# Self-attention's batch-wide products cut into one-bank pieces between its score steps, and two stage ends reordered

**Profiler page.** One profiled execution on the slowest core, in us unless ns is written; L12 is line 12 of the kernel. 1 busy time (PEld: TensorE's weight loads), 2 busy tenths in 40 slices (PEclk: granted clock), 3 DMA queues, 4 the chain that ended last, 5 costly groups with the idle time before them and its releaser, 6 DMA issues. The chain is left out here.

```text
span 2857.1 us, 42475 instructions
## 1 busy us (share of the span) xinstructions
PE 2468.0 (86%) x12659; PEld 1431.0 (50%) x12675; DVE 1589.7 (56%) x3152; ACT 1285.8 (45%) x2527; POOL 1327.9 (46%) x2202
## 2 busy tenths in 40 slices
PE   7997998999986757898898889869986983999997
PEld 4554666666644533334333343335553662666664
DVE  5884664655547755675656656368874755112211
ACT  4663444434536742554555555626663441222221
POOL 3665661344457741223324224225787323566663
PEclk9998999999998987999999999989997985999999
DMA  4001000000100003131221121010003141222222
GB/s 130 5 1 63 0 0 1 1 1 1 45 0 15 0 30 94 29 84 44 62 63 44 51 56 56 5 45 17 15 1 133 52 155 56 43 45 47 45 44 30
DMA packets 85041, 115.08 MB, mean 40 GB/s; under 512 B 13880, under 2 KB 64160, under 8 KB 83072
## 3 DMA queue, kind: packets, MB, share of 16 engines
q1 hardware_dynamic: 67936, 93.93, 10.8%
q0 software_dynamic: 16928, 18.93, 4.2%
HBM read 77.92 MB, written 34.64 MB: 39 GB/s over the span
## 5 line engine op out<-in xcount | busy, mean ns | idle before, releaser
L3111 ACT ACTIVATE L2S_pT<-L2S_t_ps 128x512 f32<-128x512 f32 (+3 forms) x768 | 351.0, 490 | 264.1 <-PE L2S_t_ps L2992 252.2
L3200 DVE TENSOR_REDUCE L2S_mx<-L2S_s_ps 128x1 f32<-128x768 f32 (+7 forms) x384 | 346.0, 951 | 85.8 <-PE L2S_s_ps L2975 83.0
L3314 POOL TENSOR_SCALAR_AFFINE_SELECT L2S_pT<-L2S_pT 128x128 f32<-128x128 f32 x512 | 150.2, 307 | 470.3 <-ACT L2S_pT L3111 463.7
L2992 PE MATMUL L2S_t_ps<-L2S_q,L2S_k 98*128 98x512 bf16 (+3 forms) x768 | 245.3, 340 | 49.2 <-ACT L2S_pT L3111 40.1
L2974 PE MATMUL L2S_s_ps<-L2S_k,L2S_q 96*128 96x512 bf16 (+3 forms) x768 | 202.8, 337 | 46.8 <-DVE L2S_mx L3200 36.2
L622 POOL TENSOR_TENSOR L_prob<-L_prob,L_rc 128x616 f32<-128x616 f32 x64 | 82.2, 1285 | 231.5 <-DVE L_rc L555 231.5
L3682 DVE TENSOR_TENSOR L3B_h<-L3B_si,L3B_u_ps 128x512 f32<-128x512 f32 x71 | 48.8, 687 | 237.3 <-PE L3B_u_ps L3625 220.1
L3599 POOL DMA_INDIRECT out<-L3B_y,L3F_rows x71 | 114.8, 1617 | 132.7 <-DVE L3B_y L3688 120.2
L2992 PEld LDWEIGHTS L2S_t_ps<-L2S_q,L2S_k 98*128 98x128 bf16 x768 | 72.1, 99 | 207.5 <-ACT L2S_pT L3111 152.6
L3009 PE MATMUL L2S_o_ps<-L2S_pT,L2S_v 128*32 128x512 f32 (+3 forms) x1536 | 174.8, 531 | 0.3
L319 PE MATMUL L_scores<-weights,L_xT 128*128 128x308 f32 x512 | 143.1, 423 | 2.2 <-ACT L_xT L442 1.6
(11 more groups left out here) (493 smaller groups left out, 5680.7 us busy)
## 6 DMA issues: line engine op xcount, KB each, us to landing
qk_parts<-L2S_part SPq DMA_DIRECT2D x96, 128.0 KB, 2.3
L2S_q<-qk_parts SPq DMA_DIRECT2D x32, 192.0 KB, 3.3
L2S_k<-qk_parts SPq DMA_DIRECT2D x32, 192.0 KB, 3.3
L2S_q<-qk_parts SPq DMA_DIRECT2D x32, 128.0 KB, 3.0
L2S_k<-qk_parts SPq DMA_DIRECT2D x32, 128.0 KB, 3.0
self_attended<-weights SPq DMA_DIRECT2D x4, 1024.0 KB, 3.9
L_xn<-self_attended SPq DMA_DIRECT2D x8, 512.0 KB, 3.5
L3F_w<-in_L_gu SPq DMA_DIRECT2D x8, 512.0 KB, 7.2
```

Source lines behind the costliest of these rows:

```text
L2992: nc.tensor.matmul(o[:, lo:512], k6[:, q % 2, j, kt * P:(kt + 1) * P], q6[:, q % 2, j, c * 512 + lo:(c + 1) * 512], start=True, stop=True) ...
L3111: nc.scalar.activation(pT[:, st % SLOTS, j, lo:512], t_ps[j % 2][:, lo:512], ACT.Exp, scale=SK).then_inc(s["exp_done"], 1)
L3200: nc.vector.tensor_reduce(dst, src, AX.X, ALU.max).then_inc(s["mx_done"], 1)
L3314: nc.gpsimd.affine_select(out=edge, in_=edge, compare_op=ALU.is_ge, fill=0.0, base=0, pattern=[[1, P]], channel_multiplier=-1).then_inc(s[ ...
```

**Timings so far.**

| | us |
|---|---|
| median of 3 runs (lowest to highest) | 2859.44 (2858.42 to 2866.33) |
| the profiled execution | 2858.86 |
| its span | 2857.1 |
| busy: TensorE / VectorE / ScalarE / GpSimd | 2468.0 / 1589.7 / 1285.8 / 1327.9 |
| the mean granted clock of TensorE | 0.943 |
| the store of self-attention's four batches is issued at | 1336.97, 1531.49, 1726.24, 1878.00 |

**Computes.**

```
# layer 2: masked self-attention on n = layernorm(x), 16 heads of 16, then cross-attention on the context
K, V, Q = n @ Wk1, n @ Wv1, n @ Wq1                       # per head
scores  = where(causal, -inf, Q @ K.T);  att = softmax(scores / 32)
a       = layernorm(n + relu((att @ V) @ Wo1 + bo1)) * g1 + b1
c       = layernorm(2 * relu(cross(a, context) @ Wo2 + bo2)) * g2 + b2
out     = layernorm(c + relu(c @ Wf + bf)) * g3 + b3
x       = x + tanh(g_xattn[2]) * out
# layer 3: cross-attention with one head, then a layernorm, a router and 8 experts
x       = x + tanh(g_xattn[3]) * softmax(q @ k.T / 16) @ v;   routed = experts(layernorm(x))
```

**Change tried.** In self-attention, the next batch's transposes and projections, its values, and the batch's output product, bias, residual and norm are cut into pieces of 512 columns that all go through the one bank `r_ps`, each between two heads of a score step. The batch's end (transposes of the attention output, product with Wo, norm, scale) moves into the first three quads of the next batch; only the last batch's end stays behind the loop, in wide buffers as before. Half of a batch's values are made in its own first quad. The peaks are spread over a quad as 2, 2, 2, 2, 3, 3, 3, 3, 2, 2 per step, each behind a given head, for all quads alike. Several engines' waits get semaphores of their own, and the output copy `y` is kept apart from `att`. In the cross-attention of layer 2, the last groups' scale and the last group's update move from GpSimd to VectorE. In the attention of layer 3, the last group's norms move in part to VectorE, the last two groups' order is changed, and products of the identity with itself are added to the tail.

```diff
+            def scaled(p, i):
+                dve.wait_ge(n_done, CH * p + i + 1)
+                link(nc.vector.tensor_tensor(c[:, p % 2, i, :], n[:, i, :], chip.vec("L2_xattn_g2"), ALU.mult))
+                nc.vector.tensor_tensor(c[:, p % 2, i, :], c[:, p % 2, i, :], chip.vec("L2_xattn_b2"), ALU.add).then_inc(c_last, 1)
+
+            def update(p, i):
+                dve.wait_ge(y_done, CH * p + i + 1)
+                link(nc.vector.tensor_tensor(f[:, p % 2, i, :], f[:, p % 2, i, :], gain[:], ALU.mult))
+                nc.vector.tensor_tensor(tile(p, i), tile(p, i), f[:, p % 2, i, :], ALU.add).then_inc(x_last, 1)
...
+                if HERE + 2 <= g < G + 2 and u in (5, 6, 7):
+                    scaled(g - 2, u - 5)
+                if HERE + 3 <= g < G + 3 and u == 0:
+                    scaled(g - 3, 3)
+                if g == G + 3 and u in (3, 5, 6, 7):
+                    if u == 3:
+                        dve.wait_ge(gain_done, 1)
+                    update(G - 1, (3, 5, 6, 7).index(u))
...
+            def keep_warm(n):
+                for _ in range(n):
+                    nc.tensor.matmul(l_ps[:, T * E:T * E + P], chip.ident[:], chip.ident[:], start=True, stop=True)
...
-                now, old = 0 <= i < G, i >= 2
+                now, old, last = 0 <= i < G, i >= 2, i >= G - 2
                 if now:
                     scores(i, 0)
                 piece(i, 0)
                 if now:
                     scores(i, 1)
                 piece(i, 1)
+                if i == G - 1:
+                    values(i - 1, 1)
+                if i == G + 1:
+                    keep_warm(20)
                 if old:
                     turn(2, i - 2, 0)
                     turn(2, i - 2, 1)
                 piece(i, 2)
+                if last:
+                    keep_warm(5)
                 if old:
                     logits(i - 2, 0)
+                if i == G - 2:
+                    keep_warm(8)
                 if now:
                     turn_p(i)
                 piece(i, 3)
...
+            def normalise2_last():
+                g = G - 1
+                dve.wait_ge(rstd2_rs, g + 1)
+                dve.wait_ge(t_full, TURN[2, g - 2, KD - 1] + 1)
+                dve.wait_ge(xn_out[g % 2], 16 * (g // 2))
+                for n in (2, 3):
+                    nc.vector.tensor_scalar(xn2[:, g % 2, n, :], tile(g, n), mv[:, 1, g % 2, n, 0:1], rs[:, 1, g % 2, n:n + 1],
+                                            ALU.subtract, ALU.mult).then_inc(xn2_last, 1)
...
-    SHARE = ((0, 0, 0, 0, 5, 5, 5, 5, 4, 0, 0, 0), (3, 2, 1, 2, 4, 4, 3, 3, 2, 0, 0, 0), (0, 2, 3, 2, 4, 4, 4, 3, 2, 0, 0, 0))
-    TURN_AT = 9
+    SHARE = (2, 2, 2, 2, 3, 3, 3, 3, 2, 2, 0, 0)
+    PEAK_AT = {0: (), 2: (0, 1), 3: (0, 1, 2)}
+    STATS = ((0, 1), (0, 3))
+    NORM = ((1, 1), (1, 2))
+    TURN_X = ((1, 3, 0), (1, 3, 2), (1, 4, 0), (1, 4, 2))
+    PROJECT = ((1, 5), (1, 6), (1, 8), (1, 9), (2, 0), (2, 3), (2, 5), (2, 8))
+    MAKE_V_NEXT = ((3, 8), (3, 11))
+    MAKE_V_OWN = ((0, 0), (0, 3))
+    TURN_A = ((0, 4, 0), (0, 4, 2), (0, 5, 0), (0, 5, 2))
+    FINISH = ((0, 6), (0, 8), (0, 9), (0, 11))
+    KEEP = ((0, 7), (0, 9), (0, 10), (1, 0))
+    NORM_Y = ((1, 6), (1, 7))
+    SCALE = ((2, 4), (2, 5), (2, 6), (2, 7))
+    SHIFT = ((3, 4), (3, 5), (3, 6), (3, 7))
...
+                    share, peaks = peaks[:SHARE[st]], peaks[SHARE[st]:]
+                    at = (q, st)
                     for j in range(4):
                         unit(q, st, j)
+                        for n, place in zip(share, PEAK_AT[SHARE[st]]):
+                            if place == j:
+                                peak(q + 1, n)
+                        if (st, j) == (2, 2) and (q or not first):
+                            turn_out(q - 1, 1)
+                        if (st, j) == (7, 0):
+                            turn_out(q, 0)
+                        if (st, j) == (10, 1) and (q + 1 < QUADS or more):
+                            turn_max(q + 1)
+                        if not first:
+                            if at in MAKE_V_OWN and j in (1, 2):
+                                make_v(2 + MAKE_V_OWN.index(at), j - 1, True)
+                            if (q, st, j) in TURN_A:
+                                turn_a(TURN_A.index((q, st, j)))
+                            if at in FINISH and j in (1, 2):
+                                finish(FINISH.index(at), j - 1)
+                            if (q, st, j) == (1, 4, 1):
+                                rstd_y()
+                            if at in NORM_Y and j == 3:
+                                norm_y(NORM_Y.index(at))
+                            if at in SCALE and j == 3:
+                                scale(SCALE.index(at))
+                        if at in KEEP and j == 3:
+                            keep(KEEP.index(at))
+                        if at in SHIFT and j == 3:
+                            add_shift(SHIFT.index(at))
+                        if more:
+                            if at in STATS and j == 3:
+                                norm_stats(STATS.index(at))
+                            if (q, st, j) == (0, 5, 3):
+                                rstd()
+                            if at in NORM and j == 3:
+                                norm(NORM.index(at))
+                            if (q, st, j) in TURN_X:
+                                turn_x(TURN_X.index((q, st, j)))
+                            if at in PROJECT and j in (1, 2):
+                                project(PROJECT.index(at), j - 1)
+                            if at in MAKE_V_NEXT and j in (1, 2):
+                                make_v(MAKE_V_NEXT.index(at), j - 1, False)
+                    done = (q, st - 2) if st > 1 else (q - 1, NS - 2 + st)
+                    if done[0] >= 0 or not first:
+                        values(*done)
+                        if done[1] in (TB // 2 - 1, NS - 1):
+                            copy_out(done[0], STEPS[done[1]][0])
...
+                def project(n, k):
+                    m, f, c = n // 4, n // 2 % 2, n % 2
+                    if k == 0:
+                        r.freed(pe, ("p", n))
+                    if n == 0 and k == 0:
+                        pe.wait_ge(s["r_act"], r.act(r.order.index(("x", 3)) + 1))
+                    mm = nc.tensor.matmul(r_ps[:], w[("L2S_Wq", "L2S_Wk")[f]][:, k, m * P:(m + 1) * P], xT[:, k, c * 512:(c + 1) * 512],
+                                          start=(k == 0), stop=(k == KD - 1))
+                    if k == KD - 1:
+                        mm.then_inc(s["r_full"], 1)
...
+                def finish(g, half):
+                    if half == 0:
+                        r.freed(pe, ("f", g))
+                    if g == 0 and half == 0:
+                        pe.wait_ge(s["r_act"], r.act(r.order.index(("a", 3)) + 1))
+                    for k in range(KD):
+                        t = 2 * g + half
+                        mm = nc.tensor.matmul(r_ps[:, half * D:(half + 1) * D], attT[:, k, t * P:(t + 1) * P], w["L2S_Wo"][:, k, :],
+                                              start=(k == 0), stop=(k == KD - 1))
+                    if half:
+                        mm.then_inc(s["r_full"], 1)
+
...
+                def project(n, k):
+                    m, f, c = n // 4, n // 2 % 2, n % 2
+                    if k == KD - 1:
+                        act.wait_ge(s["r_full"], r.full(("p", n)))
+                        act.wait_ge(s[f"written{f}"], 192 * b + (2 + m) * 96)
+                        copy(part[:, f, 0, c * 512:(c + 1) * 512], r_ps[:], "hi_done")
...
+                def project(n, k):
+                    m, f, c = n // 4, n // 2 % 2, n % 2
+                    if k < KD - 1:
+                        return
+                    cols = slice(c * 512, (c + 1) * 512)
+                    dve.wait_ge(s["hi_done"], 8 * b + n + 1)
+                    dve.wait_ge(s["split_done"], 8 * b + 5 + n)
+                    nc.vector.tensor_tensor(rest[:], r_ps[:], part[:, f, 0, cols], ALU.subtract).then_inc(s["r_dve"], 1)
+                    dve.wait_ge(s["r_dve"], r.dve(r.order.index(("p", n)) + 1))
+                    dve.wait_ge(s[f"written{f}"], 192 * b + (2 + m) * 96)
+                    nc.vector.tensor_copy(part[:, f, 1, cols], rest[:]).then_inc(s["mid_done"], 1)
+                    dve.wait_ge(s["mid_done"], 8 * b + 5 + n)
+                    nc.vector.tensor_tensor(part[:, f, 2, cols], rest[:], part[:, f, 1, cols], ALU.subtract).then_inc(s["split_done"], 1)
...
+                def scale(g):
+                    t = y[:, 2 * g:2 * g + 2, :]
+                    pool.wait_ge(s["norm_y_done"], 2 * b)
+                    chip.settle(pool)
+                    nc.gpsimd.tensor_tensor(t, t, wide(chip.vec("L2_xattn_g1").unsqueeze(1), [P, 2, D]), ALU.mult).then_inc(s["scaled"], 1)
+                    pool.wait_ge(s["scaled"], 4 * b + g + 1)
```

(198 more changed lines are left out.)

671 lines of the change are left out of this document (314 added, 357 removed).

**Outcome.** Change in run time: -2.5%.

The changed kernel takes 2786.29 us (median of 4 runs, 2784.41 to 2794.9) against 2858.93 us before: 72.6 us less, a ratio of 0.9751 with a 95% interval of 0.9732 to 0.977. The profiled execution is the slowest of the four, 2794.9 us; in its last batch the clock stood at 0.50 for some 24 us (1776 to 1800). So the two traces lie 64.0 us apart, not 72.6.

The account below looks back on a forecast made before the run. Self-attention was taken as bound by TensorE and its alternation with ScalarE and VectorE. Gains of 54 us at inner batch ends plus 7 and 6 us in the tails sum to 67 us, giving 2792 us, range 2752 to 2835.

Parts of the forecast that it names:

- two thirds of the idle time and some clock are won, 18 us at each of three batch ends, 54 us: Self-attention's three inner batch ends: moved work fills TensorE's waits, winning about 18 of 28 us each, 54 us in all.
- a third is lost since pieces that share one bank wait for one another: Self-attention's inner batch ends: only about two thirds of 28 us are won, since pieces sharing one bank wait for one another.
- the bound is TensorE's idle time, 25 us a batch, plus 3 us of clock: Self-attention: the gain is at most TensorE's idle 25 us of a 194.6 us batch plus some 3 us of clock.
- the tails add 7 and 6 us: Two tails: work moved off GpSimd saves about 7 us in one; added products regain clock worth 6 us in the other.
- The way to a slower kernel, 1.4 us of wait at each piece: Self-attention's single bank: 24 pieces' drain waits cost 34 us a batch, ending near 2894 us; chance of slower 0.06.

**Why the prediction came out right in its time and where its steps missed.**

**The outcome and its main cause.** The kernel was forecast at 2792 us and took 2786.29, 72.6 us less than before. Self-attention carries it: with the two tails put back as they were the kernel still took 2795.92 us. Within it two parts act, and neither carries the gain alone: the even spread of the peaks, and the move of the batch's end that frees the score buffers for them.

With the row-maximum products (the peaks) spread evenly over a quad's steps and nothing else changed, the kernel before gained 24.5 us (2833.39 us). With the move of the batch's end between the next batch's scores, and all that came with it, but the old bunched spread, the gain without the tails was 2857.88 - 2830.95 - 9.6 = 17.3 us. The other 20 us or so of the 62 come only when both are there, so that 44.7 us are lost when the changed kernel gets the old spread back (2830.95 us). The run with the old spread in each batch's first quad alone says where most of them lie: it took 20.1 us longer, and by the traces the first quads of the four batches are 4.3 to 5.4 us longer each. In the kernel before, an inner batch's first quad gained nothing from the even spread (62.9 us against 62.4), since the batch's end held the score buffers there; the first batch, with no such end ahead of it, gained 3.3 us in that quad. Moving the end out is what lets the spread act there. Each of these differences is uncertain by some 5 to 10 us, so 24.5 and 17.3 don't rank the two parts.

**The mechanism behind the spread.** A reduction takes VectorE 0.95 us, and with four or five in a step VectorE is full while TensorE waits for a free score buffer; some steps later there is little to reduce. Two windows of the kernel before, from one inner batch (busy us of PE, PEld, DVE, ACT, POOL), show VectorE busy for 11.36 of 12.2 us and then for 1.71:

```profile
1526.40:1538.60 12.20, 10.57 (x69) 4.22 (x66) 11.36 (x13) 7.16 (x13) 6.61 (x3) 1.00 0.24 95
...
1587.20:1599.40 12.20, 10.52 (x59) 4.70 (x59) 1.71 (x4) 5.71 (x12) 4.05 (x13) 1.00 0.04 11
```

TensorE's waits over the last three quads of an inner batch (total us, times, longest) show a part of what the even spread gains: first two lines of the kernel before, then the same two with the spread alone changed.

```profile
PE L2S_t_ps L2992 <- ACT L2S_pT L3111: 7.3, 12, 1.2
PE L2S_s_ps L2974 <- DVE L2S_mx L3200: 6.9, 10, 2.7
...
PE L2S_t_ps L2992 <- ACT L2S_pT L3111: 4.6, 6, 1.2
PE L2S_s_ps L2974 <- DVE L2S_mx L3200: 4.3, 5, 2.6
```

These quads are 7.2 us shorter, of which 4.2 are idle time and 3.0 busy time of TensorE.

**The step "two thirds of the idle time and some clock are won, 18 us at each of three batch ends, 54 us".** The size was near: self-attention ended 51 us earlier in the trace of the changed kernel, and its gain without the changed tails is 62. The attribution missed: the sum put all of it on TensorE's waits being filled by the moved work, and gave the spread half a clause and no price. The spread is worth 24.5 us by itself, and another 20 hang on it together with the move. That the sum came out near was in part luck, as the next step shows.

**The step "a third is lost since pieces that share one bank wait for one another".** This failed in its reason. No matmul of TensorE waits for that bank to be drained in the trace, and its weight loads wait for it at most 0.3 us at a time. What is lost is a wait that the new order makes: ScalarE can't overwrite the projected parts before their store has landed. That held it up for 16.4 us in three batches, and TensorE, which needs the exponentials behind it, stood for 2.6, 6.0 and 5.7 us. With the second half of the projections four steps later, and nothing else changed, these waits were gone and the kernel took 2758.36 us, 27.9 us less. That is 9.3 us a batch, near the 10 that the prediction gave away for the bank: a right size for a wrong cause. It is more than the waits alone; the mean clock of the two inner batches rose with it, from 0.96 to 0.98 and from 0.94 to 1.00.

**The step "the bound is TensorE's idle time, 25 us a batch, plus 3 us of clock".** As a bound it held: with those projections four steps later an inner batch took 169.9 us, 24.9 less than the 194.8 before. Its reason did not hold. Of these 24.9 us, 12.3 are idle time (25.0 before, 12.7 then) and 12.6 are busy time that shrank, from 169.79 to 157.23 us, for the same work. A busy time holds what the clock costs: a mean of 0.96 over 194.8 us leaves some 7.8 us, an estimate, and not the 3 us read from one window. What the rest of the 12.6 us is, isn't shown. In the changed kernel itself the clock gave nothing back: an inner batch has 0.94 to 0.96, against 0.96 before. Its third quad, with the wait for the store, has 0.87, and 0.96 to 1.00 with the wait gone.

**The step "the tails add 7 and 6 us".** The traces show 8.25 us in the tail of layer 2's cross-attention, where GpSimd's load went to VectorE, and 4.56 us in the tail of layer 3's attention, where whole stretches now run at clock 1.00 beside others at 0.68 to 0.75; putting both back cost 9.6 us. With both put back the stretches in the second tail stood at 0.50 again. The direction was right in both, and the sum of 13 agrees with the traces and is a little above the runs. How much of the 4.56 us is the added products and how much the new order wasn't tried.

**The way to a slower kernel, 1.4 us of wait at each piece,** did not come: no matmul of TensorE waited for the bank.

**What to carry to other kernels.**

Where one engine produces for another in two buffers, try spreading the items evenly over the steps: a bunch makes the consumer the slowest engine for a few steps. Here the spread was worth 24.5 us for one line, and it could act in a batch's first quad only once the other work was moved out of the buffers. When a block is cut into pieces and put elsewhere, follow each buffer that it overwrites to the store or load that must have finished, and look at where the in-order queue issues that: a piece put just behind it stops a whole stream. Don't take TensorE's busy time as a floor: for the same work it went from 169.8 to 157.2 us in a batch.

**What the runs showed of the hardware that was not expected.**

A VectorE instruction took two to three times as long beside GpSimd in these traces. In the changed kernel the cast of the parts (128x512, from SBUF to SBUF) has a median of 427 ns and a maximum of 1308; the subtraction with both inputs in SBUF has 693 and 1633; the subtraction that reads the bank in PSUM never exceeds 693. The timeline of the changed kernel (start, duration, instruction) has a slow pair beside GpSimd's scaling of the batch's end:

```profile
1398.90 1.28 POOL L3585 TENSOR_TENSOR weights<-weights,vecs 128x512 f32<-128x512 f32 x1
...
1399.16 1.31 DVE L3440 CAST L2S_part<-L2S_rest 128x512 bf16<-128x512 f32 x1
...
1400.26 1.32 POOL L3587 TENSOR_TENSOR weights<-weights,vecs 128x512 f32<-128x512 f32 x1
1400.50 1.63 DVE L3442 TENSOR_TENSOR L2S_part<-L2S_rest,L2S_part 128x512 bf16<-128x512 f32 x1
```

Each ends shortly after the GpSimd instruction that it overlaps: the cast at 1400.47 us, behind 1400.18; the subtraction at 1402.13, behind 1401.58. TensorE paid for it: its next peak, at 1402.92 us, waited 2.93 us for VectorE. The Trainium skill, page "SBUF — State Buffer", section "SBUF: two separate sides", says that VectorE and GpSimd share a pair of ports which one of them holds for a whole instruction while the other is blocked, and that VectorE contends for it with two SBUF inputs, against a GpSimd instruction that reads SBUF, or in a 2-port mode. The trace agrees for the subtraction with two SBUF inputs, with 1633 against 693 ns; in which mode the cast ran (1308 against 427 ns) it doesn't show.

Around a wait of 6 us in TensorE's stream the granted clock of 12 us was 0.62, a mean of the two levels, 2.4 and 1.2 GHz, and 0.87 over that quad; with the pieces four steps later and the wait gone, the same quad had 0.96 and the next batch 1.00. The Trainium skill, page "TensorE: Matmul & The Clock Gate", section "HAM oscillation — how this bites in real kernels", describes such drops behind gaps in the matmuls of a running kernel, and the trace agrees, with 0.62.
